# A GNN layer on one core: one superblock of edge rows fetched by SyncE, row by row

**Profile.** One profiled execution on the slowest core, in us unless ns is written; L12 is line 12 of the kernel. 1 busy time (PEld: TensorE's weight loads), 2 busy tenths in 40 slices (PEclk: granted clock), 3 DMA queues, 4 the chain that ended last, 5 costly groups with the idle time before them and its releaser, 6 DMA issues.

```text
span 2331.7 us, 19272 instructions
## 1 busy us (share of the span) xinstructions
PE 864.6 (37%) x3921; PEld 636.8 (27%) x3922; DVE 704.0 (30%) x1730; ACT 134.1 (6%) x384; POOL 1483.5 (64%) x1573
## 2 busy tenths in 40 slices
PE   5674133333433343433332434343434333421223
PEld 2232122222232222222222323222222323221222
DVE  5554123233232323232322232323232323221223
ACT  3331000000000000000000000000000000000000
POOL 6666665756666666666656666666666666666663
PEclk9887566666665666665656766666666666656666
DMA  8663111111111111111111111111111111111231
GB/s 243 205 212 111 45 45 39 49 37 45 47 45 42 45 47 44 47 45 47 46 39 49 46 45 47 45 47 45 46 45 48 43 42 46 47 44 49 63 108 51
DMA packets 95310, 144.73 MB, mean 62 GB/s; under 512 B 27337, under 2 KB 57539, under 8 KB 95219
## 3 DMA queue, kind: packets, MB, share of 16 engines
q0 software_dynamic: 50016, 102.50, 16.9%
q1 hardware_dynamic: 40567, 38.92, 5.1%
q10 hardware_dynamic: 4636, 2.51, 0.4%
HBM read 111.73 MB, written 32.09 MB: 62 GB/s over the span
## 4 chain that ended last, share of the span: by engine, by line
issue 27%; another core or an unknown queue 25%; DVEq 24%; PE 11%; DVE 10%; ACT 1%; DMA 0%; ACTq 0%
DVEq L641 4%; PE ps_y L752 4%; DVEq L647 4%; PE ps_y L831 3%; PE ps_sum L802 3%; DVE lists L623 2%; DVEq L623 2%; DVE acc L613 2%; DVEq L613 2%; DVEq L607 2%; DVEq L634 2%; DVEq L642 2%; DVEq L268 2%; DVEq L651 2%
## 5 line engine op out<-in xcount | busy, mean ns | idle before, releaser
L362 POOL DMA_INDIRECT messages<-message_table,table_row x1155 | 1094.7, 948 | 600.0 <-issue 338.8
L802 PE MATMUL ps_sum<-messages,lists 128*128 128x128 f32 x1776 | 275.2, 322 | 556.3 <-DVE acc L613 263.2
L802 PEld LDWEIGHTS ps_sum<-messages,lists 128*128 128x128 f32 x1776 | 260.2, 234 | 569.2 <-issue 568.8
L362 POOL DMA_INDIRECT lists<-message_table,table_row x288 | 273.0, 948 | 149.3 <-issue 83.0
L651 DVE SCALAR_TENSOR_TENSOR ps_node<-node_iota,scaled_iota 128x128 f32<-128x128 f32 x200 | 72.2, 361 | 840.2 <-issue 823.9
L623 DVE SCALAR_TENSOR_TENSOR lists<-ps_node,node_iota,dst_col 128x512 f32<-128x512 f32 x296 | 212.0, 748 | 157.7 <-issue 110.7
L802 PE MATMUL ps_sum<-messages,onehot 128*128 128x128 f32 x582 | 115.0, 378 | 306.8 <-DVE acc L613 125.8
L802 PEld LDWEIGHTS ps_sum<-messages,onehot 128*128 128x128 f32 x582 | 109.0, 288 | 312.4 <-issue 312.3
L802 PE MATMUL ps_sum<-lists 128*128 128x128 f32 x592 | 109.0, 360 | 221.3 <-issue 96.0
L613 DVE SCALAR_TENSOR_TENSOR acc<-ps_sum,own_tile,acc x203 | 70.2, 346 | 343.4 <-remote 143.7
L802 PEld LDWEIGHTS ps_sum<-lists 128*128 128x128 f32 x592 | 103.3, 271 | 225.6 <-issue 225.6
(11 more groups left out here) (83 smaller groups left out, 520.5 us busy)
## 6 DMA issues: line engine op xcount, KB each, us to landing
message_table<-stage SPq DMA_DIRECT2D x98, 256.0 KB
messages<-message_table,table_row POOLq DMA_INDIRECT x1155
out<-acc SPq DMA_DIRECT2D x24, 256.0 KB
lists<-message_table,table_row POOLq DMA_INDIRECT x288
acc<-in_x SPq DMA_DIRECT2D x4, 896.0 KB
early_x<-in_x,src_col POOLq DMA_INDIRECT x120
acc<-in_x ACTq DMA_DIRECT2D x2, 896.0 KB, 5.7
acc<-in_x SPq DMA_DIRECT2D x1, 832.0 KB
```

Source lines behind the costliest of these rows:

```text
L362: pool.indirect_dma_start(messages[k][0:rows, t, :], None, table_rows, bass.IndirectOffsetOnAxis(ap=flat_rows[0:rows, at + t:at + t + 1], ...
L802: ins = nc.tensor.matmul(ps_sum[:, bass.ds(q % BANKS, 1), 0:d], onehots[k][:, t, :], messages[k][:, t, :], start=(t == 0), stop=(t == tile ...
```

**Old kernel.**

| | before |
|---|---|
| median of 3 runs | 2337.31 us |
| profiled execution, its own time | 2333.45 us |
| its span | 2331.7 us |
| GpSimd busy | 1483.5 us (64%) |
| PE busy | 864.6 us (37%) |
| VectorE busy | 704.0 us (30%) |
| GpSimd's table gathers | 1155 + 288, 948 ns each |
| mean DMA rate | 62 GB/s |

**Task.**

```python
h = jnp.maximum(_layernorm(x, axis=-1), 0.0)
src, dst = edge_index                      # 200000 edges, dst sorted
xs = h[src]
msgs = jnp.zeros((xs.shape[0], 128))
for i in range(4):                         # 4 edge types
    msgs = msgs + jnp.where((edge_types == i)[:, None], xs @ W[i] + b[i], 0.0)
out = x + jax.ops.segment_sum(msgs, dst, num_segments=12500)
```

**Patch.** The full superblocks are now 15 early ones, 35 rounds of 5, 4 that GpSimd gathers behind the rounds, and one that SyncE fetches. The fetched one is the last full superblock by number, but VectorE and PE take it first behind the rounds; then come the 4, then the last one of 3 tiles. Its rows go to a part of early_x that is free once the early superblocks 0 to 2 are done. For each of 128 partitions SyncE loads 8 row numbers into registers and issues 8 transfers of 512 bytes. These instructions stand ahead of the loop that stores the settled node tiles.

```diff
--- before.py
+++ after.py
@@ -38,7 +38,8 @@
 NARROW_ROUNDS = 2
 GROUP = 14
 STATS_STEPS = 7
-LATE_ROUNDS = 2
+LATE_ROUNDS = 1
+FETCHED_SBS = 1
 STORE = 4
 Y_SLOTS = 7
 EARLY_LEAD = 8
@@ -62,15 +63,17 @@
     sb_per_chunk = P // SB_TILES
     full_sbs = edge_tiles // SB_TILES
     last_tiles = edge_tiles - full_sbs * SB_TILES
-    rounds = (full_sbs - EARLY_SBS) // SLOTS
+    rounds = (full_sbs - EARLY_SBS - FETCHED_SBS) // SLOTS
+    rest_sbs = full_sbs - EARLY_SBS - FETCHED_SBS - rounds * SLOTS
+    late_sb = EARLY_SBS + (rounds - LATE_ROUNDS) * SLOTS
+    fetched_sb = full_sbs - FETCHED_SBS
     early_tiles = EARLY_SBS * SB_TILES
     pad_dst = node_tiles * P - 1
     type_step = P
-    late_sb = full_sbs - LATE_ROUNDS * SLOTS
     stores = -(-node_tiles // STORE)
     assert d == P and n_types * P == 512 and node_tiles % GROUP == 0 and GROUP % Y_SLOTS == 0 and GROUP % 2 == 0
     assert BANKS == LAG + 1 and SLOTS > LAG
-    assert rounds * SLOTS + EARLY_SBS == full_sbs and last_tiles and edge_tail and node_tail
+    assert rest_sbs and (NARROW_ROUNDS + FETCHED_SBS) * SB_TILES < early_tiles and last_tiles and edge_tail and node_tail
     assert full_node_tiles % GROUP == GROUP - 1 and full_chunks < chunks and early_tiles <= P and pad_dst >= n_nodes and node_tiles < type_step
     assert (stores - 1) * STORE < full_node_tiles
 
@@ -151,6 +154,7 @@
     early_onehot = stage[:, key_end:key_end + SB_TILES * P].rearrange("p (t n) -> p t n", n=P)
 
     assert key_end + SB_TILES * P <= Y_SLOTS * ydim + 4 * P
+    row_tiles = [early_x[:, freed + j * SB_TILES:freed + (j + 1) * SB_TILES, :] for j in range(FETCHED_SBS)]
     type_mask = sb("type_mask", [P, SB_TILES, P])
 
     h_sums = bias[:, :].rearrange("f (t n) -> f t n", n=P)
@@ -236,6 +240,7 @@
     pair_added = sem("pair_added")
     stored = sem("stored")
 
+    rows_landed = [sem(f"rows_landed{j}") for j in range(FETCHED_SBS)]
     flat_ranges = ranges[:, :, :].rearrange("p c s -> p (c s)")
     flat_rows = table_row[:, :, :].rearrange("p c t -> p (c t)")
     flat_dst = dst_col[:, :, :].rearrange("p c t -> p (c t)")
@@ -319,6 +324,18 @@
 
             sp.wait_ge(ranges_made, 1)
             sp.dma_start(ranges[:, :, :], ranges_by_chunk[:, :, :].rearrange("c s k -> c (s k)")).then_inc(ranges_ready, 16)
+            for k in range(Y_SLOTS):
+                sp.wait_ge(y_stored[k], 16 * node_tiles // Y_SLOTS)
+            row_regs = [sp.alloc_register(f"row{t}") for t in range(SB_TILES)]
+            for j in range(FETCHED_SBS):
+                sp.wait_ge(e_used, NARROW_ROUNDS + j + 2)
+                at = (fetched_sb + j) * SB_TILES
+                for e in range(P):
+                    sp.reg_load(row_regs, flat_rows[e:e + 1, at:at + SB_TILES])
+                    for t in range(SB_TILES):
+                        row = sp.snap(row_regs[t], min_val=0, max_val=node_tiles * P * n_types - 1)
+                        sp.dma_start(row_tiles[j][e:e + 1, t, :], table_rows[bass.ds(row, 1), :]).then_inc(rows_landed[j], 16)
+
             with sp.Fori(0, stores - 1) as c:
                 sp.wait_ge(settled, c + 2)
                 sp.dma_start(out[bass.ds(c * (STORE * P), STORE * P), :].rearrange("(n p) f -> p n f", p=P),
@@ -356,7 +373,7 @@
 
             def gather(i, k, tiles=SB_TILES):
                 wait(pool, slot_free[k], i)
-                at = (EARLY_SBS + i * SLOTS + k) * SB_TILES
+                at = (EARLY_SBS + i * SLOTS + k) * SB_TILES if tiles == SB_TILES else full_sbs * SB_TILES
                 for t in range(tiles):
                     rows = edge_tail if at + t == full_edge_tiles else P
                     pool.indirect_dma_start(
@@ -366,7 +383,9 @@
             for i in range(rounds):
                 for k in range(SLOTS):
                     gather(i, k)
-            gather(rounds, 0, last_tiles)
+            for k in range(rest_sbs):
+                gather(rounds, k)
+            gather(rounds, rest_sbs, last_tiles)
 
         @block.scalar
         def _(act):
@@ -728,7 +747,11 @@
             table_rounds(EARLY_SBS * EARLY_ROUNDS, rounds - LATE_ROUNDS)
             settled_windows()
             table_rounds(rounds - LATE_ROUNDS, rounds)
-            superblock(full_sbs, onehots[0], last_tiles)
+            for j in range(FETCHED_SBS):
+                superblock(fetched_sb + j, onehots[j % SLOTS], SB_TILES)
+            for k in range(rest_sbs):
+                superblock(EARLY_SBS + rounds * SLOTS + k, onehots[(FETCHED_SBS + k) % SLOTS], SB_TILES)
+            superblock(full_sbs, onehots[(FETCHED_SBS + rest_sbs) % SLOTS], last_tiles)
             finish_windows()
 
         @block.tensor
@@ -789,17 +812,19 @@
                 pe.wait_ge(pair_done, pe.snap(first_reg, min_val=1, max_val=max_pairs + 1) + (LAG - 1))
                 pe.sem_inc(signal, 1)
 
-            def superblock(s, k, tiles, needed, frees, at_once=False):
+            def superblock(s, k, tiles, needed, frees, at_once=False, home=None, landed=None):
+                rows, landed = (messages[k], gathered[k]) if landed is None else (row_tiles[k], landed)
+                home = onehots[k if home is None else home]
                 windows, regs = load_windows(pe, s)
                 pe.reg_mov(first_reg, pair_reg)
                 with pe.Fori(0, windows):
                     q = pair()
-                    pe.wait_ge(gathered[k], needed)
+                    pe.wait_ge(landed, needed)
                     pe.wait_ge(pair_added, q)
                     for half, (a, z) in enumerate(halves(tiles)):
                         pe.wait_ge(onehot_ready[half], q)
                         for t in range(a, z):
-                            ins = nc.tensor.matmul(ps_sum[:, bass.ds(q % BANKS, 1), 0:d], onehots[k][:, t, :], messages[k][:, t, :],
+                            ins = nc.tensor.matmul(ps_sum[:, bass.ds(q % BANKS, 1), 0:d], home[:, t, :], rows[:, t, :],
                                                    start=(t == 0), stop=(t == tiles - 1))
                         ins.then_inc(pair_done if half else first_half_done, 1)
                     pe.reg_add(pair_reg, pair_reg, 1)
@@ -857,7 +882,11 @@
             table_round(EARLY_SBS * EARLY_ROUNDS, None)
             with pe.Fori(EARLY_SBS * EARLY_ROUNDS + 1, rounds) as i:
                 table_round(i, SLOTS - 1)
-            superblock(full_sbs, 0, last_tiles, rounds * 16 * SB_TILES + 16 * last_tiles, None)
+            for j in range(FETCHED_SBS):
+                superblock(fetched_sb + j, j, SB_TILES, 16 * SB_TILES * P, None if j else SLOTS - 1, home=j % SLOTS, landed=rows_landed[j])
+            for k in range(rest_sbs):
+                superblock(EARLY_SBS + rounds * SLOTS + k, k, SB_TILES, (rounds + 1) * (16 * SB_TILES), None, home=(FETCHED_SBS + k) % SLOTS)
+            superblock(full_sbs, rest_sbs, last_tiles, rounds * 16 * SB_TILES + 16 * last_tiles, None, home=(FETCHED_SBS + rest_sbs) % SLOTS)
 
 
 # ---- launch: one core; inputs and outputs as the reference has them ----
```

**Outcome.** New time over old: 1.0462, so slower.

| | before | after |
|---|---|---|
| median | 2337.36 us (8 runs) | 2444.86 us (8 runs) |
| lowest to highest | 2326.05 to 2345.93 us | 2440.52 to 2449.91 us |
| ratio | | 1.0462, interval 1.0438 to 1.0486 |
| span of the profiled execution | 2331.7 us | 2438.8 us |
| start of the last matmul of the third and of the fifteenth early superblock | 607.5 and 2007.7 us | 606.1 and 2066.7 us |

The account below looks back on a forecast made before the run. The prediction took GpSimd's gathers, one per 1.25 us, and its waits for free slots to bound the table stage, gathers binding near the end. 2337 - 10 gave 2327 us if SyncE's rows came in time; likeliest 2328, range 2312 to 2430 us.

Parts of the forecast that it names:

- 8 x 1.25 = 10 us: Table stage, GpSimd: the change takes away 8 of 1443 gathers at 1.25 us each, saving 10 us.
- near 602 us: SyncE's fetch: it starts behind the third early superblock, near 602 us.
- near 2205 us: Last superblocks: the fetched rows are wanted near 2205 us.
- the 1.56 us reckoned with: SyncE's fetch: 1600 us of room for 1024 rows leaves 1.56 us for each.
- About 1.5 us: SyncE's fetch: register operation, move and transfer, 1.34 us by medians, plus an eighth of a load make about 1.5 us a row.
- ending near 2150 us: SyncE's fetch: at about 1.5 us a row it ends near 2150 us, barely in time.
- 0.15 to 0.2 us assumed: SyncE's fetch: a row's eighth of a load of eight registers, estimated at 0.15 to 0.2 us.
- When GpSimd pauses for a slot the instructions should go faster: SyncE's fetch: its instructions speed up while GpSimd waits for a free slot, which helps; no size given.
- PE and VectorE keep all their pairs: Table stage: PE and VectorE keep all their pairs, and the 30 us tail behind the last gather stays.
- or SyncE's traffic slows VectorE's sequencer too: Risk during the fetch: SyncE's traffic slows VectorE's sequencer; the fetch ends tens to hundreds of us late; slower outcome 0.42.
- The fetched superblock fills part of the 28.2 us hole: Near the end: the fetched superblock fills part of VectorE's 28.2 us standstill, taken as waiting for the last full superblock.
- The contrary case: SyncE's fetch: three instructions at 0.69 us each, or slowed VectorE; at 1.65 us a row kernel near 2410 us; slower 0.42.

**Why the prediction was wrong.**

The main cause of the 4.6% is that SyncE's row-by-row fetch was too slow for its deadline. SyncE's instructions, and the gaps between them, take up to 0.7 us each while GpSimd gathers. The fetch took 1788 us, 1.75 us a row (1.87 us beside gathers), and ended at 2394 us, while PE wanted the rows at 2315 us; PE waited 80.3 us, and all 24 output stores waited behind the fetch as well. With half the rows fetched, at 1.84 us a row but done by 1544 us, the kernel took 1.0074 of the time before; with none, 0.9959; with all, 1.0462. With GpSimd's gathers ended before the fetch began, the same 1024 rows took 545 us.

The 107.1 us between the two profiled spans add up against a kernel in which SyncE neither loads row numbers nor fetches rows. There PE began the fetched superblock at 2258.4 us and the span was 2318.7 us; with the full fetch PE was ready for it at 2315.0 us, 56.6 us later (3.3 us of it were there at the third early superblock, ahead of the fetch; the rest is slower rounds), waited 80.3 us, and needed 43.5 instead of 60.3 us from there to the end (-16.8 us): 3 gathers were left to issue instead of 20, and the 60.3 us held a stop of VectorE for which PE waited 24.4 us. That is +120.1 us; the span without row work was 13.0 us below the one before (9.6 us by the ratio of the runs), and 120.1 - 13.0 = 107.1. This is book-keeping by PE's time. The chain that ended last runs through SyncE from 605.4 us to the landing of the last row at 2395.1 us, so by that chain the fetch's length alone sets the end in the full kernel: with rounds at their old pace PE would have waited the longer for the same rows.

Point by point:

- "8 x 1.25 = 10 us" less for GpSimd: borne out. With the row work left out the kernel was 0.41% faster, 9.6 us (interval 3.5 to 15.7), the new order of the last superblocks included.
- The fetch starts "near 602 us", the rows wanted "near 2205 us": the start was 605.4 us. The wanted time was too early; PE took up the superblock at 2258 us without row work, and in the changed kernel was ready for it at 2315 us. That left room for 1.67 us a row instead of the 1.56 us reckoned with, and the fetch missed even that.
- "About 1.5 us" a row, "ending near 2150 us": this is the step that failed. The term added the medians of three instructions in the store loop, 0.06 + 0.69 + 0.59 us. A row measured 1.75 us. By the chain's shares that is 0.86 us for the three instructions, 0.08 us for the load and 0.81 us for the gaps between them. So the gaps, which the sum put at nothing, were the missing term; the instructions and the load (0.15 to 0.2 us assumed) were priced too high, and the two errors partly cancelled. Each duration has two levels, a few tens of ns (225 for a transfer) and 0.7 us, so that its median says which level is the more frequent and not what many of them cost: in the slow fetch itself the medians are 44, 29 and 225 ns, 0.30 us together, of a row that takes 1.75 us. The store loop of the kernel before had shown a price with the gaps in it: 17 of its turns took 76.7 us (transfers from 2214.4 to 2291.1 us), 4.5 us for six instructions (two address computations, move, transfer, count, branch), 0.75 us each. Three instructions and an eighth of a load would by that have been 2.3 us a row, more than was measured, but far beyond the room.
- "When GpSimd pauses for a slot the instructions should go faster": right. A row took 0.46 us in a pause, and with no gathers beside it at all the fetch took 545 us in place of 1788. The last 93 rows gained by it too: from 2344.6 us GpSimd had no free slot, as PE stood at the fetched rows, and they took 0.54 us each. That help came only with the lateness; the pauses before it had left the pace at 1.87 us a row.
- "PE and VectorE keep all their pairs", with no price for SyncE's company in the sum: this was a second miss, though one that the late fetch covered in the full kernel. It was named only as a risk ("or SyncE's traffic slows VectorE's sequencer too"). It came true, by 53 us at the point where PE reached the fetched superblock. With register steps and loads but no transfers of rows (one at the end) the kernel took 34 us more than without row work (28 us by the medians); with the transfers alone, 16 us more (14 us). So half a fetch, in time and with no wait for it, already cost more than the spared gathers gave: that kernel took 1.0074 of the time before (1.0047 to 1.0100).
- "The fetched superblock fills part of the 28.2 us hole": wrong, though it didn't matter to the sum. Without row work the hole was 28.2 us again, in the very superblock that needs no gathered row; it ended 4.2 us behind a burst of gathers. No row was missing, and the pair of PE's that VectorE's next instruction needed had been done for 23 us. What held VectorE there wasn't tried.
- The contrary case ("at 1.65 us a row it ends at 2290 us and the kernel near 2410 us") had the mechanism, and was short by 0.1 us a row, 100 us of fetch. That its time came near is in part luck: it counted the lateness from 2205 us, and with PE ready at 2315 us a fetch that ended at 2290 us would have kept no pair waiting. The measured 2444.86 us lie 15 us above the range.

On interference the Trainium skill, page "SBUF — State Buffer", section "Who interferes with whom", says that a transfer issued from SyncE or ScalarE doesn't contend with a compute engine for SBUF's ports. By that rule the fetched rows' traffic should cost the others nothing. The runs neither bear that out nor refute it: with 1024 transfers of fixed rows the kernel took 16 us more than without row work, and the traffic isn't separated there from SyncE's issuing. What they do show is a cost outside that rule: loads and register steps without the transfers cost 34 us.

For the load of eight registers the Trainium skill, page "DMA: Bandwidth & Descriptors", section "Latency and other measured facts", has a floor of about 600 ns for a `tensor_load`. The trace agrees when no gathers ran: 701 ns at least and 795 ns in the median. Beside gathers the median was 708 ns, but single records are as short as 3 ns, so there the records can't test a floor. Over eight rows it is 0.1 us each, less than the 0.15 to 0.2 us assumed; the load did not make the fetch late.

**What to carry to other kernels.**

Price work for an idle sequencer by instructions and the gaps between them, at the pace they have beside what will run then, and take the pace from a whole loop's turns rather than from medians. Here an instruction of SyncE with its gap cost 0.5 to 0.75 us beside GpSimd's gathers, so a gather of 128 rows (1.25 us on GpSimd) became 128 rows at 1.75 us, 224 us, on SyncE. Before putting a long job ahead of other work of the same engine, check what stands behind it: here the output stores did, so that even with its consumer freed of its wait the kernel ended no earlier.

**What the runs showed of the hardware.**

- While GpSimd issues indirect gathers without a pause, many steps of other engines' sequencers, instructions and gaps alike, take about 0.70 us, register instructions included. It is seen on SyncE and VectorE. On SyncE it started some 3 us after the first gather of a burst, twice (998.8 and 2335.0 us); it ended 1 to 3 us after the last gather on SyncE, and two long stops of VectorE ended 4.2 and 4.4 us after it. With all gathers behind 555 us left out, the same 1024 rows took SyncE 545 us instead of 1788, and PE got through 904 matmuls in 200 us instead of the 441 in the 200 us before. In the changed kernel itself a row took 1.87 us while GpSimd gathered and 0.53 us while it stood. That the gathers make SyncE's steps slow is shown; what they share with the sequencers isn't.
- The effect goes between the other sequencers too: 128 register loads and some 2,000 register instructions on SyncE, with one row's transfer at their end and no engine waiting for it, made the kernel 1.45% slower than without them.
- In that state the time grows with the count of instructions, transfers or not: rows of one, two and three instructions (the last two with a load for every eight rows) took 0.68, 1.14 and 1.75 us.
